# The last output store of a fused adapter kernel, cut by rows into three DMAs

**Profile.** One profiled execution on the slowest core, in us unless ns is written; L12 is line 12 of the kernel. 1 busy time (PEld: TensorE's weight loads), 2 busy tenths in 40 slices (PEclk: granted clock), 3 DMA queues, 4 the chain that ended last, 5 costly groups with the idle time before them and its releaser, 6 DMA issues.

```text
span 227.6 us, 2477 instructions
## 1 busy us (share of the span) xinstructions
PE 206.2 (91%) x1088; PEld 74.1 (33%) x1088; DVE 85.0 (37%) x106; ACT 24.7 (11%) x62; POOL 3.0 (1%) x12
## 2 busy tenths in 40 slices
PE   7499999999999999999999999999799998987800
PEld 3155556443434333323232232322222312222200
DVE  2000010000000100148579484894942866554910
ACT  2000020000011000213120121202201300111000
POOL 0000040000000000000000000000000000000000
PEclk9889999999999999999999999999859999799555
DMA  6999999999999999999999999999999999999995
GB/s 221 433 428 441 409 475 420 420 418 464 409 449 400 441 446 403 443 443 441 415 412 420 432 435 428 423 432 429 432 432 419 438 429 429 449 420 449 412 426 245
DMA packets 5626, 95.65 MB, mean 420 GB/s; under 512 B 624, under 2 KB 624, under 8 KB 624
## 3 DMA queue, kind: packets, MB, share of 16 engines
q1 hardware_dynamic: 3456, 60.82, 62.8%
q10 hardware_dynamic: 2160, 34.69, 35.8%
HBM read 61.95 MB, written 33.55 MB: 420 GB/s over the span
## 4 chain that ended last, share of the span: by engine, by line
PE 63%; DMA 21%; DVE 11%; ACT 1%; issue 0%
PE y_ps L223 25%; DVE xs L478 10%; PE bx_ps L262 9%; DMA out_y<-xs 9%; DMA xs<-in_x 8%; PE m_ps L293 8%; PE y_ps L308 8%; PE y_ps L215 7%; DMA head_sb<-in_head 4%; PE m_ps L284 2%; PE y_ps L216 2%; PE bx_ps L269 1%; PE y_ps L244 1%; ACT m_sb L423 1%; DVE g_scaled L468 0%; PE y_ps L235 0%
## 5 line engine op out<-in xcount | busy, mean ns | idle before, releaser
L478 DVE TENSOR_TENSOR xs<-y_ps,xs 128x1024 f32<-128x1024 f32 x64 | 75.1, 1219 | 39.6 <-PE y_ps L308 39.4
L223 PE MATMUL y_ps<-xs,head_sb 128*128 128x512 f32 x128 | 57.5, 598 | 0.0
L308 PE MATMUL y_ps<-xr,m_sb 16*128 16x512 f32 x256 | 46.0, 680 | 2.4 <-ACT m_sb L423 1.4
L262 PE MATMUL bx_ps<-xs,b_sb 128*32 128x512 f32 x256 | 34.1, 635 | 1.6 <-DMA xs<-in_x 1.6
L223 PEld LDWEIGHTS y_ps<-xs,head_sb 128*128 128x128 f32 x128 | 23.5, 190 | 30.9 <-issue 30.9
L293 PE MATMUL m_ps<-up_sb,g_scaled 128*16 128x512 f32 x256 | 30.0, 602 | 0.2 <-DVE g_scaled L468 0.2
L308 PEld LDWEIGHTS y_ps<-xr,m_sb 16*128 16x128 f32 x256 | 14.6, 192 | 28.7 <-DVE xs L478 14.3
L215 PE MATMUL y_ps<-xs,head_sb 128*128 128x512 f32 x32 | 18.0, 647 | 2.9 <-DMA head_sb<-in_head 2.9
L458 DVE TENSOR_REDUCE neg_max<-m_ps 128x1 f32<-128x8 f32 x8 | 1.3, 159 | 40.5 <-PE m_ps L275 40.5
L262 PEld LDWEIGHTS bx_ps<-xs,b_sb 128*32 128x32 f32 x256 | 6.9, 113 | 24.5 <-issue 24.5
L293 PEld LDWEIGHTS m_ps<-up_sb,g_scaled 128*16 128x16 f32 x256 | 7.1, 99 | 22.2 <-issue 21.1
(11 more groups left out here) (34 smaller groups left out, 41.6 us busy)
## 6 DMA issues: line engine op xcount, KB each, us to landing
out_y<-xs ACTq DMA_DIRECT2D x12, 2048.0 KB, 20.1
xs<-in_x SPq DMA_DIRECT2D x4, 4096.0 KB, 24.9
xs<-in_x SPq DMA_DIRECT2D x8, 2048.0 KB, 18.6
xs<-in_w_main SPq DMA_DIRECT2D x4, 2048.0 KB, 26.2
xs<-in_w_main SPq DMA_DIRECT2D x2, 4096.0 KB, 19.9
out_y<-xs ACTq DMA_DIRECT2D x2, 4096.0 KB, 18.8
xs<-in_w_gq SPq DMA_DIRECT2D x4, 1280.0 KB, 12.5
up_sb<-in_up SPq DMA_DIRECT2D x1, 4096.0 KB, 29.8
```

The costliest lines, as they stand in the source:

```text
L223: mm = nc.tensor.matmul(y_ps[:, j * S:(j + 1) * S], a_sb[:, n, :], w_ring[:, at, j * S:(j + 1) * S], start=(n == 0), stop=(n == C - 1))
L262: mm = nc.tensor.matmul(bx_ps[at:at + TILE, :], b_sb[:, b, c * R:c * R + TILE], chunks(b, c), start=(c < 4), stop=(c >= C - 4))
L308: mm = nc.tensor.matmul(y_ps[:, bank * S:(bank + 1) * S], m_sb[rows, b % 2, i * P:(i + 1) * P], xr[rows, b % 2, :], start=True, stop=True)
L478: nc.vector.tensor_tensor(at, y_ps[:, pair:pair + 2 * S], at, ALU.add).then_inc(y_added, 1)
```

**Timings so far.**

| | before |
|---|---|
| time, median of 3 runs | 229.34 us (228.69 to 229.39) |
| profiled execution, its own time | 229.4 us |
| span of the profiled execution | 227.6 us |
| PE busy | 206.2 us (91%) |
| DVE busy | 85.0 us (37%) |
| ACT busy | 24.7 us (11%) |
| DMA moved | 95.65 MB, mean 420 GB/s |
| bytes to and from HBM | 61.95 MB read, 33.55 MB written |

**Reference program.**

```python
h    = einsum('bni,bri->bnr', x, B[ids])          # adapter picked by batch, rank 16
c    = einsum('bnr,bor->bno', h, A[ids])          # 2048 features
base = einsum('bsi,oi->bso', c, W_org)
q    = einsum('bi,ki->bk', c.mean(axis=1), Wq)
co   = softmax(einsum('bk,ek->be', q, keys) / sqrt(128))
d    = einsum('be,bser,ero->bso', co, einsum('bsi,eir->bser', c, down), up)
y    = x + base + d                               # x: 8 x 512 x 2048, float32
```

**Patch.** The second half of the last batch (y 7, 2 MB) is stored by three DMAs from the same queue, of rows 0 to 111, 112 to 119 and 120 to 127, issued one behind the other. They add to the same semaphore, and SyncE's last wait counts three DMAs in place of one. The bytes and their places are the same.

```diff
+        LAST_ROWS = ((0, 112), (112, 120), (120, 128))
...
-            for n in range(NB * XH - HALVES, NB * XH):
+            for n in range(NB * XH - HALVES, NB * XH - 1):
                 if n // XH not in WHOLE_Y or n % XH == 0:
                     sp.wait_ge(stored[n % HALVES], 16 * len(range(n % HALVES, n + 1, HALVES)))
+            sp.wait_ge(stored[(NB * XH - 1) % HALVES],
+                       16 * (len(range((NB * XH - 1) % HALVES, NB * XH - 1, HALVES)) + len(LAST_ROWS)))
...
+            def store_last():
+                act.wait_ge(y_added, NB * C // 2)
+                for first, end in LAST_ROWS:
+                    act.dma_start(y[LAST, first:end, HC:C, :].rearrange("p c t -> p (c t)"),
+                                  chunks(LAST, HC, HC)[first:end, :]).then_inc(stored[(NB * XH - 1) % HALVES], 16)
...
             store(LAST, 0)
-            store(LAST, 1)
+            store_last()
```

**Outcome.** The edit cost 1.5% of the run time.

| | before | after |
|---|---|---|
| time, median of 6 runs | 229.37 us (228.69 to 229.79) | 232.72 us (231.71 to 233.33) |
| span of the profiled execution | 227.6 us | 230.8 us |
| PE busy | 206.2 us | 206.7 us |
| mean DMA rate over the span | 420 GB/s | 414 GB/s |

The ratio of after to before is 1.0146, with a 95% interval of 1.013 to 1.0162: slower by 3.35 us.

What follows compares the result with a forecast made beforehand. The prediction took the DMA engines to bound the kernel's end. It weighed -0.6, 0 and +0.6 us, with a slight lean to the first, into 229.2 us, range 228.5 to 230.1.

Steps and rivals of the forecast that it cites:

- The end is set by the engine that empties last, not by the issue of the store.: Kernel's end: last store issued at 216.9 us, said to land 9.9 us later at 226.8 us, with DMA engines full until they thin out.
- A packet is a row of 16 KB and takes 0.61 us.: Last store: each row is one 16 KB packet, estimated at 0.61 us from 427 GB/s over 16 engines.
- each outcome that was weighed (-0.6, 0 and +0.6 us): Kernel's end: sooner if late engines are relieved, unchanged if on both sides, later if the last engine gets a ninth row.
- The two 8-row DMAs fall on the same eight engines, which then carry nine rows.: Last store: both small DMAs use the lowest-numbered eight engines, giving these 9 rows and the others 7, where all had 8.
- The strongest way to the slower side: the latest engine gets the ninth row, 229.9 us.: Kernel's end: the lone last packet's engine gets the ninth row, adding 0.6 us to 229.34 us.
- The two more issues stay hidden.: ScalarE, at the last store: two extra issues cost 2 x 0.34 us, hidden behind a backlog of some 1.5 MB.

**Why the prediction was wrong.**

The kernel became 3.35 us slower (229.37 to 232.72 us, ratio 1.013 to 1.0162), where 229.2 us was forecast, with 228.5 to 230.1 us as the range.

The main cause: cut into 112 rows and two times 8 rows, the store is read from SBUF in blocks of consecutive rows, and this makes packets slow. A packet here is one row of 16 KB that one DMA engine moves; it takes 0.611 us in the kernel before and up to 2.27 us after. With 112 and 16 rows, so that each engine has 8 rows as before, the kernel still took 232.20 us against 229.42 us. Two DMAs of rows 0 to 63 and 64 to 127 took 231.75 us; two of the even and of the odd rows took 229.44 us. Crossing the two sides settled which side it is (the last 2 MB then go to other rows of y): consecutive rows of SBUF written to interleaved rows of HBM took 231.66 us against 229.15 us, interleaved rows of SBUF written to consecutive rows of HBM 229.25 us. That the engines get in each other's way, by reading the same parts of SBUF at the same time, is the explanation that fits this; it is argued below.

Point by point:

- *The end is set by the engine that empties last, not by the issue of the store.* Right. The last store is issued at 216.8 us after and 216.9 us before, and the span grew by 3.2 us behind it. The time of its landing was misread, though: 226.8 us was read from the shortest time to landing of any store, 9.9 us, and the last store's own is 10.2 us, to 227.1 us. These 0.3 us change nothing of the outcome.
- *A packet is a row of 16 KB and takes 0.61 us.* Here the prediction failed. The time was right for the kernel before, where all of the last 128 rows took 0.611 us, but it was carried over to a DMA of other rows, as if a packet's time were a property of its size alone. After, 24 of the last 128 rows took over 0.8 us. With a fixed time, each outcome that was weighed (-0.6, 0 and +0.6 us) was a whole number of packets of fixed length, and none could reach +3.35 us.
- *The two 8-row DMAs fall on the same eight engines, which then carry nine rows.* Half shown: there are 16 more completions (small packets, one from each engine that a DMA uses), 8 for each of the two DMAs, so each uses eight engines. And strung together by their times, so that each packet of an engine starts as its last one ends, the packets that end last have both extra rows behind the seven. This agrees with the Trainium skill, DMA: Bandwidth & Descriptors, section "Why a DMA increments its semaphore by 16 and not by 1", by which such a DMA uses the largest number of engines, up to 16, that divides its rows: 16 for 112 rows, 8 for 8. That it is the lowest-numbered ones no run here shows, as the trace does not name a packet's engine.
- *The strongest way to the slower side: the latest engine gets the ninth row, 229.9 us.* The engine that ends last after does have nine rows, and the ninth is worth some 0.6 us of the 3.37 us by which the last string of packets ends later. The other 2.8 us are slow packets: 1.37 us before its first row of the last store and 1.4 us among its seven rows. Without the ninth row the kernel took 0.5 us less (232.20 against 232.72 us), but the intervals overlap, so the ninth row's share is not measured by itself.
- *The two more issues stay hidden.* Right, though they were sized too small: not 0.34 us each but 1.0 and 1.5 us. Three DMAs of all 128 rows, cut along the columns into the same bytes, took 229.45 us against 229.42 us.

Why consecutive rows would collide and interleaved ones would not: the Trainium skill, SBUF — State Buffer, section "Door 1: The DMA port swizzle (why `[64,N]` ≈ `[32,N]`)", says that DMA reaches SBUF over 16 ports and that rows 0 to 63 lie on only 8 of them, and by its table the even rows reach all 16. The runs agree with that in their order (231.75 us for the halves, 229.44 us for even and odd), and so do the 11 packets of 1.27 or 1.28 us in the kernel with halves, near 2 x 0.611, as two engines that take turns on one port would have. By the same table rows 112 to 127 lie on four ports. Which engine reads which row is not in the trace, so that packets are slow because they collide on a port is argued, for the halves and for the 112 rows alike, and not shown. The slow packets start early: a packet of the store before, which still had all 128 rows, took 1.97 us while the 112 rows were being read by engines that were ahead.

**What to carry to other kernels.**

How long a DMA engine takes for a packet depends on which rows of SBUF are being read with it: 0.611 us or up to 2.27 us for the same 16 KB here. Cut a store of 128 rows along its columns, or take every second row, and nothing was lost (229.45 and 229.44 us against 229.42 us); cut it into blocks of consecutive rows, and even with equal counts on all engines it cost 2.3 to 2.8 us, with a 2 MB store at the end of the kernel. Before weighing who gets how many packets, ask whether their length will stay the same: DMA share and GB/s of one window of a profile give it, as the share times 16 engines, divided by the packets per us.

**What the runs showed of the hardware.**

- A DMA share of about 1 does not mean full speed: from 220 to 222 us the kernel after had a share of 1.10 at 385 GB/s, where the kernel before had 1.00 at 426 GB/s. A slow packet counts as busy for all of its time.
- One string of packets ended behind the others already in the kernel before: its last completion is at 226.67 us, the next at 225.99 us and the first at 224.40 us. It was as far behind in the store before, whose last two completions are at 221.81 and 221.12 us, so the lag comes from there. What caused it was not tried.
- Issued one behind the other on ScalarE, three DMAs took 0.34, 1.0 and 1.5 us (sorted, not in their order) to issue in the kernel after, and 0.34, 1.2 and 1.2 us when cut along the columns, where a store issued alone takes 0.34 us.
